# One four-tile product per granule in SBUF, the high part of DVE's tile copied to PSUM

## The edit

In granules with a tile for DVE, DVE makes one product of all four tiles in SBUF, and PSUM no longer holds a product. The tile that DVE subtracts is now tile number `parts` (behind POOL's), no longer the last. ACT's high part covers it too (`split + 1` tiles in one instruction), and ACT copies it a second time, rounded to fp32r, into the PSUM tile `hi_p`, from which DVE takes it for its subtraction. TensorE makes the same number of products: the high ones of DVE's tile come with the others', its low one ahead of POOL's. Loads wait for one semaphore less. ACT no longer waits for the load of w0 ahead of its first instruction, and its first instruction, which its table load precedes, has one wait left.

```diff
@@ tiles @@
-        hi = [sb(f"hi{j}", [P, MOST[j], CHUNK], F32R) for j in range(GRANULES)]
-        lo = [sb(f"lo{j}", [P, MOST[j], CHUNK], F32R) for j in range(GRANULES)]
-        hi_d = sb("hi_d", [P, len(DVE_GRANULES), CHUNK], F32R)
-        lo_d = sb("lo_d", [P, len(DVE_GRANULES), CHUNK], F32R)
+        hi = [sb(f"hi{j}", [P, MOST[j] + (j in DVE_GRANULES), CHUNK], F32R) for j in range(GRANULES)]
+        lo = [sb(f"lo{j}", [P, MOST[j] + (j in DVE_GRANULES), CHUNK], F32R) for j in range(GRANULES)]
-        prod_d = psum("prod_d", [P, CHUNK])
+        hi_p = psum("hi_p", [P, CHUNK])
@@ sync: load_near, load_other @@
                     sp.wait_ge(prod_ready, number(i, 1) + 1)
-                    if dve_split(i, 1):
-                        sp.wait_ge(prod_d_ready, dve_number(i, 1))
@@ tensor: contract @@
-                for t in range(parts, whole):
+                for t in range(parts + parts_d, GROUP):
...
-                    for t in range(parts):
+                    for t in range(parts + parts_d):
                         pe.matmul(acc[:, :], w_hi[t], hi[j][:, t, :], start=False, stop=False)
                         pe.matmul(acc[:, :], w_lo[t], hi[j][:, t, :], start=False, stop=False)
                 if parts_d:
-                    d, at = dve_number(i, j), dve_place(j)
-                    pe.wait_ge(hi_d_ready, d)
-                    pe.matmul(acc[:, :], w_hi[whole], hi_d[:, at, :], start=False, stop=False)
-                    pe.matmul(acc[:, :], w_lo[whole], hi_d[:, at, :], start=False, stop=False)
-                    pe.wait_ge(lo_d_ready, d)
-                    pe.matmul(acc[:, :], w_hi[whole], lo_d[:, at, :], start=False, stop=False)
+                    pe.wait_ge(lo_d_ready, dve_number(i, j))
+                    pe.matmul(acc[:, :], w_hi[parts], lo[j][:, parts, :], start=False, stop=False)
@@ vector @@
-                whole = GROUP - in_psum
-                dve.tensor_tensor(prod[:, place(j), 0:whole, :], fields[:, 0:whole, :],
-                                  by.unsqueeze(1).broadcast_to([P, whole, CHUNK]), ALU.mult).then_inc(prod_ready, 1)
-
-            def multiply_d(i, j, fields, by):
-                d = dve_number(i, j)
-                if d > 1:
-
-                    dve.wait_ge(lo_d_ready, d - 1)
-                dve.tensor_tensor(prod_d[:, :], fields[:, GROUP - 1, :], by, ALU.mult).then_inc(prod_d_ready, 1)
+                dve.tensor_tensor(prod[:, place(j), :, :], fields, by.unsqueeze(1).broadcast_to([P, GROUP, CHUNK]),
+                                  ALU.mult).then_inc(prod_ready, 1)

             def make_lo_d(i, j):
-                dve.wait_ge(hi_d_ready, dve_number(i, j))
+                parts = split(i, j)
+                dve.wait_ge(hi_p_ready, dve_number(i, j))
                 if i > 1:
                     dve.wait_ge(granule_done, number(i - 1, j) + 1)
-                dve.tensor_tensor(lo_d[:, dve_place(j), :], prod_d[:, :], hi_d[:, dve_place(j), :].bitcast(F32),
+                dve.tensor_tensor(lo[j][:, parts, :], prod[:, place(j), parts, :], hi_p[:, :],
                                   ALU.subtract).then_inc(lo_d_ready, 1)
@@ scalar @@
-                some = slice(0, split(i, j))
+                some = slice(0, split(i, j) + dve_split(i, j))
                 act.wait_ge(prod_ready, number(i, j) + 1)
                 act.activation(hi[j][:, some, :], prod[:, place(j), some, :], ACT.Copy).then_inc(hi_ready, 1)

-            def make_hi_d(i, j):
+            def make_hi_p(i, j):
                 if not dve_split(i, j):
                     return
-                act.wait_ge(prod_d_ready, dve_number(i, j))
-                if i > 1:
-                    act.wait_ge(granule_done, number(i - 1, j) + 1)
-                act.activation(hi_d[:, dve_place(j), :], prod_d[:, :], ACT.Copy).then_inc(hi_d_ready, 1)
+                if dve_number(i, j) > 1:
+
+                    act.wait_ge(lo_d_ready, dve_number(i, j) - 1)
+                act.activation(hi_p[:, :].bitcast(F32R), prod[:, place(j), split(i, j), :],
+                               ACT.Copy).then_inc(hi_p_ready, 1)
@@ scalar: leave_hidden0 @@
-                if i > 2:
-                    act.wait_ge(prod_d_ready, dve_number(i - 2, DVE_GRANULES[-1]))
@@ scalar: start @@
-            act.wait_ge(w0_loaded[1], 16)
             leave_hidden0(0)
```

More of the change, by code:

```diff
@@ L65, in dve_number @@
     return len(DVE_GRANULES) * (i - 1) + DVE_GRANULES.index(j) + 1
-def dve_place(j):
-    return DVE_GRANULES.index(j)
 def cin_kernel(nc, x_near, x_other, x_pair, x_cols, w0, w1, ident, out):
@@ L171, in cin_kernel @@
         lo_ready = sem("lo_ready")
-        prod_d_ready = sem("prod_d_ready")
-        hi_d_ready = sem("hi_d_ready")
+        hi_p_ready = sem("hi_p_ready")
         lo_d_ready = sem("lo_d_ready")
@@ L262, in _ @@
                         sp.wait_ge(prod_ready, number(i, j) + 1)
-                        if dve_split(i, j):
-                            sp.wait_ge(prod_d_ready, dve_number(i, j))
                         load_other(i + 1, j)
@@ L285, in contract @@
                 n, parts, parts_d = number(i, j), split(i, j), dve_split(i, j)
-                whole = GROUP - parts_d
                 pe.wait_ge(prod_ready, n + 1)
-                for t in range(parts, whole):
-                    mm = pe.matmul(acc[:, :], w[t], prod[:, place(j), t, :], start=closes[0] and t == parts,
+                for t in range(parts + parts_d, GROUP):
+                    mm = pe.matmul(acc[:, :], w[t], prod[:, place(j), t, :], start=closes[0] and t == parts + parts_d,
                                    stop=closes[1] and not parts and t == GROUP - 1)
@@ L324, in opening @@
                     for _ in range(IDLE_PRODUCTS[i][t]):
-                        pe.matmul(prod_d[:, 0:P], v[:, 0:P], v[:, 0:P], start=True, stop=True)
+                        pe.matmul(hi_p[:, 0:P], v[:, 0:P], v[:, 0:P], start=True, stop=True)
                     if i == 0:
@@ L405, in _, with multiply @@
         def _(dve):
-            def multiply(i, j, fields, by, in_psum=0):
+            def multiply(i, j, fields, by):
                 if before(i, j) is not None:
                     dve.wait_ge(granule_done, before(i, j) + 1)
-                whole = GROUP - in_psum
-                dve.tensor_tensor(prod[:, place(j), 0:whole, :], fields[:, 0:whole, :],
-                                  by.unsqueeze(1).broadcast_to([P, whole, CHUNK]), ALU.mult).then_inc(prod_ready, 1)
-            def multiply_d(i, j, fields, by):
-                d = dve_number(i, j)
-                if d > 1:
-                    dve.wait_ge(lo_d_ready, d - 1)
-                dve.tensor_tensor(prod_d[:, :], fields[:, GROUP - 1, :], by, ALU.mult).then_inc(prod_d_ready, 1)
+                dve.tensor_tensor(prod[:, place(j), :, :], fields, by.unsqueeze(1).broadcast_to([P, GROUP, CHUNK]),
+                                  ALU.mult).then_inc(prod_ready, 1)
             def make_lo_d(i, j):
-                dve.wait_ge(hi_d_ready, dve_number(i, j))
+                parts = split(i, j)
+                dve.wait_ge(hi_p_ready, dve_number(i, j))
                 if i > 1:
                     dve.wait_ge(granule_done, number(i - 1, j) + 1)
-                dve.tensor_tensor(lo_d[:, dve_place(j), :], prod_d[:, :], hi_d[:, dve_place(j), :].bitcast(F32),
+                dve.tensor_tensor(lo[j][:, parts, :], prod[:, place(j), parts, :], hi_p[:, :],
                                   ALU.subtract).then_inc(lo_d_ready, 1)
@@ L487, in layer1 @@
                 dve.wait_ge(h1_ready, 2 * (i + 1))
-                multiply(i, j, tiles_of(i, j), h1[:, i % 2, :], dve_split(i, j))
+                multiply(i, j, tiles_of(i, j), h1[:, i % 2, :])
             def tiles_of(i, j):
@@ L495, in tiles_of @@
                 return xn[:, i % XN_RING, NEAR:NEAR + GROUP, :]
-            def layer1_d(i, j):
-                if dve_split(i, j):
-                    multiply_d(i, j, tiles_of(i, j), h1[:, i % 2, :])
             def sum_pair(i):
@@ L511, in _ @@
                     layer1(i, 1)
-                    layer1_d(i, 1)
                     if i == 1:
@@ L525, in _ @@
                         make_stack_lo((i + 1) // 2)
-                    layer1_d(i, 2)
                     layer1(i, 3)
@@ L529, in _ @@
                         make_lo_d(i, 2)
-                    layer1_d(i, 3)
                     layer1(i, 4)
@@ L686, in _ @@
                     make_hi(i, 1)
-                    make_hi_d(i, 1)
+                    make_hi_p(i, 1)
                     copy_fields(2)
@@ L693, in _ @@
                     make_hi(i, 2)
-                    make_hi_d(i, 2)
+                    make_hi_p(i, 2)
                     if i + 2 <= last:
@@ L697, in _ @@
                     make_hi(i, 3)
-                    make_hi_d(i, 3)
+                    make_hi_p(i, 3)
                     if i < last:
```

## What the kernel has to compute

```python
def _cin(x, Ws, bs):
    B, F, D = x.shape
    h = x
    directs = []
    n_layers = len(Ws)
    for i, (W, b) in enumerate(zip(Ws, bs)):
        O = W.shape[0]
        H = h.shape[1]
        z = jnp.einsum('bhd,bmd,ohm->bod', h, x, W.reshape(O, H, F))
        z = jax.nn.relu(z + b[None, :, None])
        if i < n_layers - 1:
            half = O // 2
            h, direct = (z[:, :half, :], z[:, half:, :])
        else:
            direct = z
        directs.append(direct)
    out = jnp.concatenate(directs, axis=1)
    return jnp.sum(out, axis=-1)
```

## Where the time went without the edit

| | |
|---|---|
| median of 3 runs | 510.37 us (510.04 to 510.75) |
| the profiled execution's own time | 510.65 us |
| its span | 508.8 us |
| PE, DVE, POOL, ACT busy | 499.6, 477.1, 480.0, 395.8 us |
| DVE: product of four tiles / of three / of one in PSUM | 2.28 / 1.75 / 0.69 us |
| DVE: subtraction for `lo_d` | 0.69 us, 93 times |
| ACT: high part of three tiles / of two / `hi_d` | 1.49 / 1.05 / 0.59 us |
| ACT: copy of one tile from SBUF to PSUM (`shared<-xn`) | 0.60 us |
| chain of waits that ended last | PE 89%, DMA 6%, ACT, POOL, DVE 1% each |
| HBM read | 152.67 MB, 301 GB/s over the span |

### One profiled run, no edit

The page is one execution under the profiler, slowest core; times in us unless marked ns, Lnnn a source line. Parts: engine busy times, 40 slices in busy tenths (PEclk is TensorE's granted clock), DMA queues, the critical chain, the costliest instruction groups (busy, mean ns, idle before and its releaser), DMA issues.

```text
span 508.8 us, 6043 instructions
## 1 busy us (share of the span) xinstructions
PE 499.6 (98%) x1982; PEld 362.2 (71%) x1982; DVE 477.1 (94%) x440; ACT 395.8 (78%) x477; POOL 480.0 (94%) x167
## 2 busy tenths in 40 slices
PE   8999999999999999999999999999999999999996
PEld 6456777777777777777777777777777777777774
DVE  3889999999999999999999999999999999999882
ACT  0768887969778797887969788796987879788861
POOL 0698999999999999999999999999999999999992
PEclk9999999999999999999999999999999999999998
DMA  8998898798898978898788889879889898897600
GB/s 307 416 378 324 339 339 318 277 324 319 288 354 287 325 303 302 331 323 334 287 323 290 300 336 346 310 264 321 325 289 351 304 316 303 310 329 289 232 15 22
DMA packets 23646, 153.32 MB, mean 301 GB/s; under 512 B 2688, under 2 KB 4864, under 8 KB 7488
## 3 DMA queue, kind: packets, MB, share of 16 engines
q1 hardware_dynamic: 23616, 152.94, 81.7%
HBM read 152.67 MB, written 0.26 MB: 301 GB/s over the span
## 4 chain that ended last, share of the span: by engine, by line
PE 89%; DMA 6%; ACT 1%; POOL 1%; SPq 1%; DVE 1%; issue 0%; DVEq 0%; ACTq 0%
PE acc L289 20%; PE acc L306 18%; PE acc L294 18%; PE acc L295 17%; PE acc L300 4%; PE acc L299 4%; PE acc L302 4%; DMA xo<-in_x_other 3%; PE u L343 3%; DMA xn<-in_x_near 2%; POOL lo L586 1%; PE acc L368 1%; ACT hi L596 1%; DVE prod L410 0%; SPq L228 0%
## 5 line engine op out<-in xcount | busy, mean ns | idle before, releaser
L586 POOL TENSOR_TENSOR lo<-prod,hi 128x1536 fp32r<-128x1536 f32 (+2 forms) x158 | 474.0, 3114 | 3.2 <-ACT hi L596 3.2
L596 ACT ACTIVATE hi<-prod 128x1536 fp32r<-128x1536 f32 (+2 forms) x158 | 205.8, 1303 | 37.8 <-DVE prod L410 36.7
L294 PE MATMUL acc<-hi,w_hi 128*128 128x512 f32 x407 | 211.5, 520 | 0.0
L410 DVE TENSOR_TENSOR prod<-xo,h 128x1536 f32<-128x1536 f32 (+1 forms) x96 | 186.1, 1938 | 2.0 <-PE acc L306 0.9
L295 PE MATMUL acc<-hi,w_lo 128*128 128x512 f32 x407 | 159.7, 392 | 0.0
L306 PE MATMUL acc<-lo,w_hi 128*128 128x512 f32 x407 | 119.3, 392 | 2.0 <-POOL lo L586 2.0
L294 PEld LDWEIGHTS acc<-hi,w_hi 128*128 128x128 f32 x407 | 76.4, 188 | 42.9 <-issue 25.2
L295 PEld LDWEIGHTS acc<-hi,w_lo 128*128 128x128 f32 x407 | 76.6, 188 | 42.2 <-issue 30.5
L289 PE MATMUL acc<-prod,w1s 128*128 128x512 f32 x204 | 104.3, 596 | 0.8 <-POOL w_lo L580 0.5
L306 PEld LDWEIGHTS acc<-lo,w_hi 128*128 128x128 f32 x407 | 76.2, 188 | 20.1 <-POOL lo L586 3.3
L410 DVE TENSOR_TENSOR prod<-xn,shared 128x2048 f32<-128x2048 f32 x30 | 68.3, 2278 | 1.7 <-issue 1.7
(11 more groups left out here) (54 smaller groups left out, 323.6 us busy)
## 6 DMA issues: line engine op xcount, KB each, us to landing
xo<-in_x_other SPq DMA_DIRECT2D x96, 1024.0 KB, 5.2
xn<-in_x_near SPq DMA_DIRECT2D x30, 1280.0 KB, 5.5
xp<-in_x_pair SPq DMA_DIRECT2D x15, 384.0 KB, 8.0
xt<-in_x_cols SPq DMA_DIRECT2D x16, 128.0 KB, 7.8
xn<-in_x_near SPq DMA_DIRECT2D x2, 768.0 KB, 6.7
xn<-in_x_near SPq DMA_DIRECT2D x2, 512.0 KB, 7.2
w1s<-in_w SPq DMA_DIRECT2D x2, 512.0 KB, 11.2
w_small<-in_w SPq DMA_DIRECT2D x1, 547.5 KB, 5.5
```

The costliest lines, as they stand in the source:

```text
L294: pe.matmul(acc[:, :], w_hi[t], hi[j][:, t, :], start=False, stop=False)
L410: dve.tensor_tensor(prod[:, place(j), 0:whole, :], fields[:, 0:whole, :], by.unsqueeze(1).broadcast_to([P, whole, CHUNK]), ALU.mult).then_ ...
L586: pool.tensor_tensor(lo[j][:, some, :], prod[:, place(j), some, :], hi[j][:, some, :].bitcast(F32), ALU.subtract).then_inc(lo_ready, 1)
L596: act.activation(hi[j][:, some, :], prod[:, place(j), some, :], ACT.Copy).then_inc(hi_ready, 1)
```

## A guess before measuring

The prediction took TensorE and GpSimd to bound the kernel from 52 to 490 us, counting 0 there. It summed 510.4 + 0.4 (longer high part) - 0.1 (loads issued earlier) to about 510.7 us, range 509.3 to 512.0.

## Measured

About level: a run takes 0.30% more time than it did.

The changed kernel takes 511.91 us (median of 11 runs, 511.51 to 513.35), the kernel before 510.48 us beside it. The ratio is 1.0030, with a 95% interval of 1.0021 to 1.0039: slower by 1.4 us. The profiled execution took 512.46 us, with a span of 510.6 us against 508.8 us: 1.8 us more, where the medians differ by 1.4.

A forecast was written before the change was run, and what follows sets the result against it.

The forecast's parts named there:

- The long stage: From 52 to 490 us, PE stays the limit though ACT copies about 41 us more, reaching some 92%; counted 0.
- The slower end of 515 us by a starved POOL: ACT, late 0.44 us three times a chunk, lets POOL run dry 0.15 us in each of 30 chunks: 515 us.
- The gain of the early table load: In the opening, the 1.28 us table load leaves the path, but DVE's fourth product still starts at 22.91 us.
- the opening's path: From x_near's landing at 40.06 us through ACT and POOL to PE at 51.9 us, one longer high part: +0.4 us.

## Afterwards

### Why the prediction was wrong

The prediction said: no difference beyond 0.2%, 510.7 us. Measured were 511.91 us against 510.48, slower by 0.3% (0.21 to 0.39%); the time lies within the range that was given (509.3 to 512.0 us). Slower by more than 0.2% had been given a chance of 0.22.

**The long stage costs nothing: right in the changed kernel, but only as PE came late to it.** The prediction counted 0 for 52 to 490 us, since PE had no gap there. ACT's share rose to 90%, near the 92% that was forecast (a tile more costs 0.44 us), and PE took from the last product of layer 0 in chunk 2 to that in chunk 30 424.3 us after (54.68 to 478.97) and 424.5 us before (52.71 to 477.19). The slower end of 515 us by a starved POOL did not come. With ACT's copy of the fields moved ahead in chunk 1, PE came earlier, and the same stretch took 425.65 us in that kernel's profiled execution (52.84 to 478.49): PE stood 0.42 us in chunk 3 and 0.44 us in chunk 5 until ACT had copied the second half of layer 0's sums. So ACT's queue there had less room than the count of 0 took for granted.

**The gain of the early table load ends at the loads of x_other: right for DVE, wrong for what it does to others.** The prediction let the table load (1.28 us) leave the path and ended its gain at the loads of x_other, on which DVE's fourth product of chunk 0 waits. That product began at 23.21 us in the changed kernel, and at 22.90 us in the kernel before with only the table load early, where it had been 22.91. But POOL, which does not wait for those loads at first, ran up to 1 us ahead (an instruction of 30.73 us began at 29.78), and that changed which of its instructions a small subtraction of DVE met, that of w0's low part (32x256, both inputs in SBUF). In the kernel before, the early table alone brought the ratio to 1.0025 (511.84 us); with one operand of that subtraction in PSUM as well it was 0.9995 (510.15 us). In the changed kernel the table put back late was worse still: 1.0056 (513.15 us), and 1.0015 (511.26 us) with the operand in PSUM. So what the early table brought hung on the timing of POOL and DVE near 32 us.

**The step that failed is the opening's path.** The prediction followed the chain that had ended last in the kernel before (x_near's landing at 40.06 us, ACT, POOL, PE at 51.9 us) and put +0.4 us there for one longer high part. It left out a chain that was almost as tight 10 us earlier and on which all the changed pieces lie in a row: ACT's high part and copy of granule 1 in chunk 1, the copy of the fields queued behind them, DVE's product with these fields, its subtraction for w0, its product of granule 2, and only then the first low part of DVE, for which PE had already stood 0.47 us at 35.08 us. There the low part came 2.28 us later, where the sum had one tile more, 0.4 us, for the whole opening. The 2.28 us are 0.54 us (ACT starts the high part later, as the product is announced only when all four tiles are done), 0.43 us (ACT copies a tile more), 0.46 us (the subtraction, held by POOL), 0.54 us (the product of granule 2, four tiles in place of three) and 0.30 us by which DVE was late from the loads on in this execution, which is most likely scatter.

**The main cause of the measured outcome** is this late first low part in chunk 1, through ACT's order: PE stood 3.38 us for it, in place of 0.47 us. With only ACT's copy of the fields moved ahead of the first high part of chunk 1, PE stood 1.03 us and the ratio to the kernel before fell from 1.0030 (1.0021 to 1.0039) to 1.0007 (0.9997 to 1.0017).

**The half clock was not foreseen, and matters less than it looks.** After the 3.38 us PE ran near half clock for 4 us (granted clock 0.57 from 38.2 to 42.2 us, products 0.43 us apart in place of 0.23), which put another 1.59 us between the kernels, 3.87 us in all. Of these 1.90 us were given back within a chunk, as PE no longer met its two waits for POOL. With 12 idle products on zeros put ahead of PE's wait the clock stayed at 1.00, and the changed kernel still took 511.77 us, 1.0022 (1.0014 to 1.0031) of the kernel before: PE came early to chunk 3 and stood 1.00 us there for ACT's copy of layer 0's sums. In the changed kernel with the table load late the clock read 0.50 from 38 to 40 us, after 3.38 us of standing; in the kernel before with the table load early PE stood 2.83 us and the clock read 1.00 all the way from 33 to 52 us. The Trainium skill, "TensorE: Matmul & The Clock Gate", section "Part 1: The HAM clock gate", says that the array's clock is gated by its own recent activity and has the two levels 1.2 and 2.4 GHz; the trace agrees, with 1.00 and 0.50 of the full clock.

What is left of the change with ACT's order mended, 0.0007, can't be told from 0. The profiles of that kernel and of the one with idle products have the wait of PE in chunk 3 end at 66.1 us, where the kernel before was at 65.5 us. That ACT's longer high parts cause this, at a cost of some 0.6 us, is argued and not shown: the kernel before with the table load early, whose ACT copies no tile more, stood 0.87 us at the same place.

### What to carry to other kernels

Where two or three engines have no gap, a delay ahead of that stage goes to the end, less what later waits it spares (3.87 us in chunk 1 became 1.8 us here), and the chain that ended last is only one of several in an opening: go through every wait of the critical engine there, the short ones of 0.5 us too, and lay the changed instructions along each. A copy that other work hangs on does not belong behind work that has just been made longer; one line moved took back three quarters of the loss. And a gain ahead of a shared resource is to be read with the partner's instruction that it will meet, not as a saving.

### What the runs showed of the hardware

DVE's subtraction with both inputs in SBUF ends 0.27 to 0.28 us after the instruction of POOL that was under way when it began, in each of six kernels, and the profile books the whole wait as its own duration: 0.47, 0.88, 0.93, 1.04, 1.89 and 1.92 us for the same 32x256 elements, against 0.41 us with one operand in PSUM while POOL worked. The Trainium skill, "SBUF — State Buffer", section "SBUF: two separate sides", says that DVE and GpSimd share a pair of ports as an exclusive lock for a whole instruction, which a DVE instruction with two SBUF inputs takes too against a GpSimd instruction that reads SBUF, and that the one which starts later fully blocks; the trace agrees, by these numbers. DVE's other products and subtractions in the long stage have one operand in PSUM and show no such spread: each of the 93 low parts of 128x512 takes 671 to 693 ns before and 673 to 691 ns after.

A table load of ACT stands ahead of its instruction's own wait but behind a separate wait before it: with one of two waits taken out of the program it moved from 12.95 to 0.73 us, and with that wait put back into the changed kernel it stood at 12.98 us again.

One of the eleven executions of the changed kernel with the table load late and that operand in PSUM took 2885.7 us; the other ten took 510.8 to 511.86 us, and its ratio is taken from the ten. The long one has PE's products 1.28 us apart (the median from start to start), where 0.23 us is usual, under a granted clock that reads 1.0:

```profile
1006.26 1.62 PE L284 MATMUL acc<-hi,w_lo 128*128 128x512 f32 x1
1007.54 1.62 PE L283 MATMUL acc<-hi,w_hi 128*128 128x512 f32 x1
```

No run here shows what caused it.
